# Pair sums of scan states by accumulating DMA, and silu of the first MLP as one ScalarE function

**Profile.** How to read it: one execution, slowest core, us unless ns; L and a number is a source line. 1 busy time by engine, 2 the same in 40 slices (tenths; PEclk the granted TensorE clock), 3 DMA queues, 4 the chain that set the end, 5 groups by cost and what they waited for, 6 DMA issues and landing times. The chain is left out here.

```text
span 514.3 us, 4913 instructions
## 1 busy us (share of the span) xinstructions
PE 471.9 (92%) x1360; PEld 248.6 (48%) x1360; DVE 399.4 (78%) x503; ACT 274.6 (53%) x435; POOL 308.9 (60%) x267
## 2 busy tenths in 40 slices
PE   4897995299999998999999998999999999999995
PEld 2332441154444443444444444355665566788883
DVE  2499999779998989988889998887898953444442
ACT  3883984244335623533272374368898734555541
POOL 0149998548885766735656875744687662455540
PEclk9979999759999999989999999899999999999998
DMA  7246865214472544215454522232243100100001
GB/s 215 78 166 238 239 216 182 73 61 136 153 187 78 155 113 145 73 54 157 148 150 117 171 84 80 83 95 90 86 149 116 61 0 0 41 1 1 0 0 42
DMA packets 34299, 54.43 MB, mean 106 GB/s; under 512 B 5528, under 2 KB 11336, under 8 KB 34272
## 3 DMA queue, kind: packets, MB, share of 16 engines
q1 hardware_dynamic: 34272, 54.12, 33.7%
HBM read 52.75 MB, written 1.34 MB: 105 GB/s over the span
## 5 line engine op out<-in xcount | busy, mean ns | idle before, releaser
L905 POOL TENSOR_TENSOR hC<-hs,Cs 128x512 f32<-128x512 f32 x128 | 197.7, 1559 | 77.2 <-DVE hs L1025 38.3
L1025 DVE TENSOR_TENSOR_SCAN hs<-dA,dBu 128x512 f32<-128x512 f32 x128 | 151.6, 1213 | 6.0
L755 ACT ACTIVATE dA<-delta,nA 128x510 f32<-128x510 f32 x128 | 87.0, 687 | 96.2 <-DVE hs L1025 95.8
L566 PE MATMUL Y<-hC,id_sb 128*128 128x512 f32 x256 | 123.1, 608 | 8.5 <-POOL hC L905 8.4
L644 PE MATMUL PB<-early,w_sb 128*128 128x512 f32 (+1 forms) x208 | 98.2, 617 | 3.5 <-DVE xT L1069 1.9
L648 PE MATMUL PB<-xT,wr 128*128 128x512 f32 x384 | 98.5, 405 | 2.2 <-DVE xT L1069 1.0
L1018 DVE TENSOR_TENSOR dBu<-du,Bs 128x1024 f32<-128x1024 f32 x64 | 91.8, 1435 | 1.8 <-DMA Bs<-rows 1.6
L648 PEld LDWEIGHTS PB<-xT,wr 128*128 128x128 f32 x384 | 71.5, 188 | 24.7 <-issue 7.3
L566 PEld LDWEIGHTS Y<-hC,id_sb 128*128 128x128 f32 x256 | 48.1, 193 | 72.0 <-issue 49.1
L678 PE MATMUL DN<-act_t,w_sb 128*128 128x512 f32 (+1 forms) x168 | 78.2, 595 | 1.0 <-issue 1.0
L644 PEld LDWEIGHTS PB<-early,w_sb 128*128 128x128 f32 (+1 forms) x208 | 39.5, 192 | 56.6 <-issue 51.6
(11 more groups left out here) (116 smaller groups left out, 425.5 us busy)
## 6 DMA issues: line engine op xcount, KB each, us to landing
Bs<-rows SPq DMA_DIRECT2D x64, 256.0 KB, 3.8
Cs<-rows SPq DMA_DIRECT2D x64, 256.0 KB, 3.9
cbs<-rows SPq DMA_DIRECT2D x8, 256.0 KB, 3.5
w_sb<-in_w1T SPq DMA_DIRECT2D x4, 396.0 KB, 6.0
w_sb<-in_w3T SPq DMA_DIRECT2D x4, 396.0 KB, 4.3
w_sb<-in_w2T SPq DMA_DIRECT2D x6, 256.0 KB, 3.8
x_sb<-in_x SPq DMA_DIRECT2D x1, 1024.0 KB, 8.3
pk<-in_pkG SPq DMA_DIRECT2D x4, 256.0 KB, 2.7
```

The costliest lines, as they stand in the source:

```text
L566: nc.tensor.matmul(Y[j][:, :], id_sb[:, :], hC[:, j, s % RC, :], start=False, stop=(n == DS - 1)).then_inc(y_done[j], 1)
L755: nc.scalar.activation(dA[j][:, :].rearrange("p (b l) -> p b l", b=HB)[:, :, 1:L], delta[:, ph % 2, j, :].rearrange("p (b l) -> p b l", b= ...
L905: nc.gpsimd.tensor_tensor(hC[:, j, s % RC, :], hs[:, s % RH, j, :], Cs[:, s % RBC, :], ALU.mult).then_inc(hc_ready, 1)
L1025: nc.vector.tensor_tensor_scan(hs[:, s % RH, j, :], dA[j][:, :], dBu[:, s % RU, j, :], 0.0, ALU.mult, ALU.add).then_inc(h_ready, 1)
```

**Timings so far.**

| | before |
| --- | --- |
| median of 3 executions | 516.16 us (515.08 to 516.26) |
| the profiled execution's own time | 516.05 us |
| its span in the profile | 514.3 us |
| TensorE (PE) busy | 471.9 us, 92% |
| VectorE (DVE) busy | 399.4 us, 78% |
| GpSimd (POOL) busy | 308.9 us, 60% |
| ScalarE (ACT) busy | 274.6 us, 53% |
| granted TensorE clock, mean | 0.966 |

**Task.**

```python
# state-space block, both layers
def step(state, inp):
    d, b, c, u = inp
    dA = jnp.exp(d[..., None] * A)
    state = state * dA + (d * u)[..., None] * b[:, None, :]
    y = jnp.einsum('bdn,bn->bd', state, c)        # sum over 16 states
    return (state, y)
y = y + D[None, :, None] * x
y = y * silu(z)
...
# MLP of layer 0: 8 experts (top 2) and a shared one, F = 176
h1 = jnp.einsum('th,efh->etf', x, we1)
h3 = jnp.einsum('th,efh->etf', x, we3)
act = jax.nn.silu(h1) * h3
routed = jnp.einsum('etf,ehf,te->th', act, we2, c)
# MLP of layer 1: gelu gate, 2048 wide, weights unpacked from 4 bits
```

**Change tried.** Within quarters 1, 2 and 3 the first 14 states are taken in pairs: GpSimd multiplies both states as before, then issues a DMA that adds the `hC` of the even state to that of the odd one (both channel halves at once), and TensorE sums only the odd one. The last two states of each quarter, and all of quarter 0, are summed as before. `hC` gets a fourth slot, and TensorE's sums lag the scans by three states instead of two. In the first MLP, ScalarE's Silu takes the place of Tanh, and the VectorE operation that finished silu is gone, with the factor 0.5 on the gain. `ORDER` is a new list of the same steps.

```diff
-LEAD, LAG = 2, 2
-RBC, RU, RH, RC = 3, 2, 2, 3
+LEAD, LAG = 2, 3
+RBC, RU, RH, RC = 3, 2, 2, 4
+PAIR_END = 14
-def paired(ph, j):
-    return False
+def paired(s):
+    ph, n = divmod(s, DS)
+    return ph in (1, 2, 3,) and n < PAIR_END
...
# TensorE, sum_state
-                if paired(ph, j):
+                if paired(s):
                     if n % 2 == 0:
                         return
-                    pe.wait_ge(pair_ready[j], pairs(s, j))
+                    pe.wait_ge(*pair_landed(s))
                 else:
                     pe.wait_ge(hc_ready, 2 * s + j + 1)
...
# TensorE, up: the bank of h1 is free
-                    h1, h3 = (s1_done, fi + 1), ...
+                    h1, h3 = (th_ready, fi + 1), ...
# ScalarE, tanh
-                    nc.scalar.activation(thf[0:rows, :], up1[0:rows, :], ACT.Tanh, scale=0.5).then_inc(th_ready, 1)
+                    nc.scalar.activation(thf[0:rows, :], up1[0:rows, :], ACT.Silu).then_inc(th_ready, 1)
# GpSimd, scan
-                if s >= RC:
-                    pool.wait_ge(y_done[j], sums(s - RC, j))
...
+                if s >= RC and paired(s - RC) and (s - RC) % 2 == 0:
+                    pool.wait_ge(*pair_landed(s - RC + 1))
+                elif s >= RC:
+                    pool.wait_ge(y_done[j], sums(s - RC))
...
-                if j == 1 and paired(ph, 0) and n % 2:
-                    pool.wait_ge(hc_ready, 2 * s + 1)
-                    nc.gpsimd.tensor_tensor(hC[:, 0, s % RC, :], hC[:, 0, s % RC, :], hC[:, 0, (s - 1) % RC, :],
-                                            ALU.add).then_inc(pair_ready[0], 1)
+                if j == 1 and paired(s) and n % 2:
+                    pool.wait_ge(hc_ready, 2 * s + 2)
+                    nc.gpsimd.dma_start(hC_of[s % RC], hC_of[(s - 1) % RC], accum_op=ALU.add).then_inc(pair_ready[(pairs(s) - 1) % 2], 16)
# VectorE
-            link(nc.vector.tensor_scalar(tg[:, 2:3], tg[:, 2:3], 0.5, None, ALU.mult))
...
                 dve.wait_ge(th_ready, fi + 1)
                 if k <= 2:
-                    nc.vector.scalar_tensor_tensor(thf[0:r, :], thf[0:r, :], 1.0, up1[0:r, :],
-                                                   ALU.add, ALU.mult).then_inc(s1_done, 1)
                     dve.wait_ge(h3_ready, fi + 1)
-                    dve.wait_ge(s1_done, fi + 1)
```

Of `ORDER`, three lines of before and the three that answer to them (`s20.1` is state 20, half 1; `up`, `tanh`, `mul`, `cb`, `down` are the steps of an MLP tile):

```diff
-up1.2 s20.0 s20.1 unpack0 tanh1.2 s21.0 s21.1 down1.1 mul1.2 cb1.2
-up1.3 tanh1.3 s22.0 down1.2 s22.1 mul1.3 cb1.3
-up1.4 s23.0 tanh1.4 s23.1 s24.0 p2.0 mul1.4 cb1.4 s24.1 s25.0
+up1.2 tanh1.2 s20.0 s20.1 mul1.2 cb1.2 s21.0
+up1.3 s21.1 tanh1.3 s22.0 s22.1 s23.0 s23.1 mul1.3 down1.1 cb1.3
+up1.4 s24.0 s24.1 down1.2 tanh1.4 s25.0 down1.3 mul1.4 p2.0 cb1.4 s25.1
```

More of the change, by code:

```diff
@@ L70, in first_tile, with sums, pairs @@
     return [0, 0, T0, 2 * T0, 2 * T0 + T1][k]
-def paired(ph, j):
-    return False
-def sums(s, j):
+def paired(s):
     ph, n = divmod(s, DS)
[L82 to L89, removed]
+    return ph in (1, 2, 3,) and n < PAIR_END
+def sums(s):
+    return sum(not paired(q) or q % 2 for q in range(s + 1))
+def pairs(s):
+    return sum(paired(q) and q % 2 for q in range(s + 1))
 def conv_halves(ph):
@@ L129 @@
 ORDER = """
[L130 to L135, removed]
@@ L136 @@
-up1.2 s20.0 s20.1 unpack0 tanh1.2 s21.0 s21.1 down1.1 mul1.2 cb1.2
-up1.3 tanh1.3 s22.0 down1.2 s22.1 mul1.3 cb1.3
-up1.4 s23.0 tanh1.4 s23.1 s24.0 p2.0 mul1.4 cb1.4 s24.1 s25.0
[L139 to L174, removed]
-up3.15 tanh3.15 mul3.15 split43
[L176 to L180, removed]
@@ L181 @@
-up4.5 tanh4.5 mul4.5 down4.4 split49 dsplit4.5
-up4.6 tanh4.6 mul4.6 split50 down4.5 dsplit4.6
-up4.7 down4.6 tanh4.7 mul4.7 split51 dsplit4.7
[L184 to L191, removed]
+i0.0 i0.1 c0.0 c0.1 i1.0 i1.1 z0.0 z0.1 p0.0 z0.2 z0.3 c1.0 c1.1 p0.1 p0.2 lead0 p1.0 s0.0 i2.0 s0.1 s1.0 p1.1
+   s1.1 s2.0 p1.2 s2.1 s3.0 s3.1 s4.0 s4.1 s5.0 s5.1 c2.0 i2.1 s6.0 s6.1 s7.0 s7.1 c2.1 s8.0 i3.0 s8.1 s9.0 s9.1
+   c3.0 s10.0 s10.1 s11.0 s11.1 s12.0 i3.1 s12.1 s13.0 s13.1 s14.0 s14.1 c3.1 lead1 s15.0 s15.1 gate0.0 gate0.1
+   gate0.2 gate0.3 s16.0 x1.0 s16.1 x1.1 s17.0 s17.1 x1.2 s18.0 x1.3
@@ new lines @@
+up1.0 tanh1.0 x1.4 s18.1 unpack0 s19.0 s19.1 mul1.0 cb1.0
+up1.1 z1.0 tanh1.1 down1.0 z1.1 z1.2 mul1.1 cb1.1
+up1.2 tanh1.2 s20.0 s20.1 mul1.2 cb1.2 s21.0
+up1.3 s21.1 tanh1.3 s22.0 s22.1 s23.0 s23.1 mul1.3 down1.1 cb1.3
+up1.4 s24.0 s24.1 down1.2 tanh1.4 s25.0 down1.3 mul1.4 p2.0 cb1.4 s25.1
+up1.5 tanh1.5 s26.0 mul1.5 p2.1 down1.4 deq0 cb1.5
+up1.6 tanh1.6 s26.1 s27.0 down1.5 s27.1 mul1.6 cb1.6
+up1.7 tanh1.7 z1.3 s28.0 s28.1 unpack1 p2.2 mul1.7 cb1.7
+up1.8 s29.0 tanh1.8 s29.1 s30.0 mul1.8 down1.6 down1.7 cb1.8 deq1
@@ new lines @@
+up1.9 tanh1.9 mul1.9 cb1.9 s30.1
+up1.10 tanh1.10 s31.0 s31.1 gate1.0 lead2 s32.0 s32.1 s33.0 down1.8 down1.9 gate1.1 mul1.10 gate1.2 cb1.10
+up1.11 gate1.3 tanh1.11 down1.10 s33.1 x2.0 s34.0 mul1.11 s34.1 x2.1
+up1.12 s35.0 s35.1 tanh1.12 s36.0 s36.1 s37.0 x2.2 down1.11 s37.1 mul1.12 x2.3
+up2.0 tanh2.0 mul2.0 unpack2 x2.4 cb2.0 down1.12 post1.0 post1.1 s38.0
+up2.1 tanh2.1 s38.1 s39.0 mul2.1 cb2.1 down2.0
+up2.2 tanh2.2 s39.1 s40.0 mul2.2 cb2.2 down2.1 deq2 p3.0
+up2.3 tanh2.3 mul2.3 cb2.3
+up2.4 tanh2.4 unpack4 s40.1 z2.0 z2.1 mul2.4 cb2.4 down2.2 down2.3 z2.2 s41.0 deq4
@@ new lines @@
+up2.5 tanh2.5 p3.1 mul2.5 cb2.5 s41.1 s42.0 s42.1
+up2.6 tanh2.6 unpack3 s43.0 mul2.6 cb2.6 down2.4 down2.5 deq3
+up2.7 tanh2.7 down2.6 s43.1 s44.0 p3.2 z2.3 mul2.7 cb2.7 s44.1
+up2.8 s45.0 s45.1 tanh2.8 down2.7 s46.0 s46.1 mul2.8 cb2.8
+up2.9 tanh2.9 s47.0 s47.1 mul2.9 cb2.9 gate2.0 lead3 s48.0 down2.8
+up2.10 tanh2.10 gate2.1 s48.1 s49.0 mul2.10 gate2.2 cb2.10
+up2.11 unpack8 tanh2.11 gate2.3 s49.1 x3.0 down2.9 down2.10 s50.0 s50.1 mul2.11 x3.1 split26
+up2.12 tanh2.12 s51.0 mul2.12 s51.1 s52.0 s52.1 s53.0 split27 s53.1 down2.11 down2.12 s54.0
@@ new lines @@
+up3.0 deq8 tanh3.0 mul3.0 post2.0 post2.1 split28
+up3.1 tanh3.1 unpack5 s54.1 down3.0 mul3.1 deq5 split29
+up3.2 tanh3.2 s55.0 unpack9 down3.1 down3.2 s55.1 mul3.2 split30
+up3.3 deq9 tanh3.3 mul3.3 split31
+up3.4 tanh3.4 s56.0 mul3.4 split32 s56.1 down3.3 z3.0 z3.1
+up3.5 down3.4 tanh3.5 unpack6 z3.2 mul3.5 deq6 split33
+up3.6 tanh3.6 s57.0 unpack10 s57.1 s58.0 s58.1 down3.5 mul3.6 down3.6 split34
+up3.7 deq10 tanh3.7 mul3.7 split35
+up3.8 tanh3.8 z3.3 s59.0 mul3.8 unpack7 s59.1 down3.7 deq7 down3.8 split36
@@ new lines @@
+up3.9 tanh3.9 mul3.9 split37
+up3.10 s60.0 s60.1 tanh3.10 down3.9 unpack11 s61.0 s61.1 mul3.10 deq11 split38
+up3.11 tanh3.11 mul3.11 split39 down3.10 s62.0 s62.1 s63.0 down3.11
+up3.12 s63.1 tanh3.12 gate3.0 mul3.12 split40 gate3.1
+up3.13 tanh3.13 mul3.13 split41 gate3.2
+up3.14 tanh3.14 mul3.14 down3.12 gate3.3 down3.13 down3.14 x4.0 x4.1 split42
+up3.15 tanh3.15 mul3.15 split43
+up4.0 tanh4.0 down3.15 mul4.0 post3.0 post3.1 split44 dsplit4.0
+up4.1 tanh4.1 mul4.1 split45 dsplit4.1 down4.0
+up4.2 tanh4.2 mul4.2 down4.1 split46 dsplit4.2
@@ new lines @@
+up4.3 tanh4.3 mul4.3 split47 down4.2 dsplit4.3
+up4.4 tanh4.4 mul4.4 split48 down4.3 dsplit4.4
+up4.5 tanh4.5 mul4.5 split49 down4.4 dsplit4.5
+up4.6 down4.5 tanh4.6 mul4.6 split50 dsplit4.6
+up4.7 down4.6 tanh4.7 mul4.7 split51 dsplit4.7
+up4.8 down4.7 tanh4.8 mul4.8 split52 dsplit4.8
+up4.9 tanh4.9 mul4.9 split53 down4.8 dsplit4.9
+up4.10 down4.9 tanh4.10 mul4.10 split54 dsplit4.10
+up4.11 tanh4.11 down4.10 mul4.11 split55 dsplit4.11
+up4.12 tanh4.12 mul4.12 split56 dsplit4.12 down4.11
+up4.13 tanh4.13 mul4.13 down4.12 split57 dsplit4.13
@@ L192 @@
+up4.14 tanh4.14 down4.13 mul4.14 dsplit4.14
+up4.15 tanh4.15 down4.14 down4.15 mul4.15 dsplit4.15 post4.0 post4.1
 """
@@ L225, in in_order @@
     assert at["inp", PH - 1, 1] < at["cb", 1, 0]
+    assert at["gate", PH - 1, 1] < at["dsplit", PH, 0]
     assert at["scan", 2 * DS, 1] < at["pre", 3, 1]
@@ L279, in flamingo_kernel @@
         low_sb = sb("low_sb", [P, E * E])
+        with nc.sbuf_tensor("hC_last", [P, NJ, HT], F32) as hC_last:
+            pass
         low_high = sb("low_high", [P, 2 * H + 2 * HT], F32R)
@@ L312, in flamingo_kernel @@
         hs = sb("hs", [P, RH, NJ, HT])
-        hC = sb("hC", [P, NJ, RC, HT])
+        hC = sb("hC", [P, NJ, RC - 1, HT])
+        hC_of = [hC[:, :, n, :] for n in range(RC - 1)]
+        hC_of.append(hC_last[:, :, :])
         stats = sb("stats", [P, NT, 6])
@@ L370, in flamingo_kernel @@
             g_ready gT_ready xg_done xnT_ready xT_ready xl_ready whi_ready wlo_ready vhi_ready vlo_ready ahi_ready alo_ready logit_ready er_ready c_ready cP_ready cT_ready
-            h1_ready h3_ready th_ready s1_done s2_done act0_ready act1_ready dn_first dn_done oT_ready oTT_ready
+            h1_ready h3_ready th_ready s2_done act0_ready act1_ready dn_first dn_done oT_ready oTT_ready
             xo_done pb_ready deq_done tg_ready A_ready dve_chain""".split()
@@ L377, in flamingo_kernel, with pair_landed @@
```

(41 more changed lines are left out.)

**Outcome.** The edit cost 4.7% of the run time.

| | before | after |
| --- | --- | --- |
| median of 4 executions | 515.62 us (513.78 to 516.26) | 538.70 us (536.33 to 541.17) |
| ratio, 95% interval | | 1.047 (1.0432 to 1.0508) |
| span of the profiled execution | 514.3 us | 536.3 us |
| TensorE busy | 471.9 us | 452.8 us |
| VectorE busy | 399.4 us | 413.2 us |

The account below looks back on a forecast made before the run. TensorE was taken to bound the scan stage, with VectorE close behind. With 38 us off TensorE, 17.5 off VectorE and packing at about 88%, the stage takes 277 us, 18 less: 498 us, range 482 to 515.

Parts of the forecast that it names:

- TensorE was busy for 87, 98 and 95% of three windows: Scan stage of quarters 1 to 3, about 95 to 390 us: TensorE's busy shares, from which it bounds the stage.
- TensorE is relieved of 42 matmuls, 38 us: In the scan stage, 14 of 16 states paired in three quarters; 0.9 us per matmul, TensorE's 280 us become about 242.
- VectorE is relieved of 17.5 us, from 262 to 244 in the stage: In the scan stage, the 26 operations that finish silu leave VectorE, whose 262 us become about 244.
- The accumulating DMAs have time to land; GpSimd has room: In the scan stage, 21 DMAs land in time: a state every 6.8 us, four slots, GpSimd busy 192 of 295 us.
- Up to two table loads per tile, 67 us on ScalarE: In the 26 silu tiles, up to two loads of 1.28 us each; ScalarE was busy for 151 of 295 us.
- The rival that was priced at 531 us: In the scan stage, loads and silu delay exponentials, VectorE idles; half hidden, stage about 310 us; slower had chance 0.15.
- Two engines at one level pack at 88%, for a gain of 18 us: In the scan stage, TensorE and VectorE packed at about 88% give 277 us, 18 less; at 95%, about 257.
- The new order was taken as neutral: The prediction has no term for the new order of steps and gives it no size.

**Why the prediction was wrong.**

The change took 42 identity matmuls off TensorE by adding pairs of scan states with 21 accumulating DMAs, took 26 operations off VectorE by a silu in one ScalarE function, and was forecast at 498 us (482 to 515). It measured 538.7 against 515.6, a ratio of 1.047.

**The main cause: the accumulating DMAs that GpSimd issues make VectorE stand.** With the 21 DMAs and the waits for them taken out (the even states left out of the sums, all else kept) the kernel took 511.5 us, 27.2 less than with them. VectorE was busy for 386.5 us instead of 413.2, 26.7 less with the same instructions, and its idle time stayed the same (123.1 us with the DMAs, 123.2 without). In the trace of the changed kernel, a GpSimd operation behind a DMA issue starts before the issue has ended, and the next one before that one has ended (184.31 to 186.04, then 185.54 to 187.26 us). A VectorE operation that reads from SBUF alone gets no turn between them: it stands for the whole run and counts as busy. The product `dBu`, 1.45 us in the median, took up to 4.52 us; before the change it never took more than 2.26. With a small fill on GpSimd behind each DMA and a wait for it, the DMAs all in place, the overlap and the long operations were gone, VectorE was back at 389.3 us, and the kernel took 525.2 us, 13.5 less. So it is the overlap behind the issue, and not the transfer, that makes VectorE stand; ending it gave back half of what the DMAs cost.

The Trainium skill's page "SBUF — State Buffer", section "SBUF: two separate sides", says that VectorE and GpSimd have one pair of ports in common, and that of a VectorE operation with two SBUF inputs and a GpSimd operation that reads SBUF the one that starts first holds the pair for its whole instruction. The collisions before the change agree: a `dBu` of 2.25 us, begun at 288.78, ended 1.08 us after the end of the GpSimd multiply of 1.27 us that had begun at 288.68. Behind a DMA issue the trace differs: the `dBu` of 4.52 us got no turn where one GpSimd instruction ended, and ended 1.09 us after the last of three.

Step by step:

- *TensorE was busy for 87, 98 and 95% of three windows.* The first figure is 86.69 us read as a share; of the window's 95 us it is 91%. The sum goes by the 280 us of all three and does not rest on it.
- *TensorE is relieved of 42 matmuls, 38 us.* The matmuls went: 84 records fewer (no sum's record was missing: 256 before, for 128 sums), and the sums' busy time fell from 123.1 to 86.2 us. But TensorE's own total fell by only 19 us. Its other matmuls took longer (the group `PB<-early,w_sb` 106.4 us instead of 98.2), at a mean granted clock of 0.936 instead of 0.966 (1 is the level of 2.4 GHz). With no DMAs at all, the 42 matmuls in or out made 24.6 us of TensorE's busy time (470.4 against 445.8) and 10.6 us of the kernel's.
- *VectorE is relieved of 17.5 us, from 262 to 244 in the stage.* This is the step that failed. The 26 operations went, but what stayed grew by 31 us (413.2 - 399.4 + 17.5): 17 us in `dBu`, 8 us in the first shift of the weight unpacking (461 to 1122 ns), the rest in smaller ones. From 98 us to the last scan VectorE's work rose from 282.6 to 295.9 us. The forecast took the durations of before as fixed, when an engine that gets in their way got new work.
- *The accumulating DMAs have time to land; GpSimd has room.* They landed in 6.7 us, and TensorE waited 5.2 us for two of them. An issue takes GpSimd 1.2 us, 26 us in all, and there was room. Room by busy share was the wrong question; the cost was what the issue did to the operations behind it, which the forecast put at nothing without a reason.
- *Up to two table loads per tile, 67 us on ScalarE.* There were 39 more loads, 50 us. With Tanh in Silu's place, which takes 44 loads away, the changed kernel took 534.9 us against 538.7, with overlapping intervals. The rival that was priced at 531 us, loads that hold up the scans, came near the measured time by luck: the run does not bear out its reason.
- *Two engines at one level pack at 88%, for a gain of 18 us.* Without DMAs and without the added loads the kernel took 510.0 us, a gain of 4.7. From 98 us to the last scan TensorE was then busy for 90%, near the forecast, but with 280 us of work where 38 off its 305 would be 267. So even with the costs gone this term was too large by 13 us; the mean granted clock there was 0.94 against 0.96, and how much of the 13 us that explains is not shown.
- *The new order was taken as neutral.* It stands in no term of the forecast. Silu and the new order with no state paired took 522.1 us, 7 us more than the kernel before beside it. The share of the order in that was not separated; that pairs alone in the old order took 541.4 us shows that it is not the main cause.

What stays open: 13.7 us between the kernel with emptied GpSimd (525.2) and the one without DMAs (511.5), of which 11 us are idle time of VectorE. Waits point to GpSimd's later products (ScalarE waited 25.1 us for them, against 15.4), but the fills, the issues' own time and the transfers are all in that kernel, and no run separates them.

**What to carry to other kernels.**

Before work is given to GpSimd, look at which VectorE operations meet it: list the shortest, median and longest duration of one VectorE instruction, and where the longest is nearly a GpSimd operation above the shortest (here 2.26 against 1.19 us, beside a multiply of 1.27), they collide already. A new GpSimd instruction, even one that only issues a DMA, is then priced by what it does to those, and not by GpSimd's busy share. When work is taken off the busiest engine and the next one is close behind, count on a part of it only: here TensorE was busy for 96% of the stretch and VectorE for 89%, and 42 matmuls off TensorE, forecast at 38 us, were worth 10.6 us with the DMAs left out.

**What the runs showed of the hardware.**

- An accumulating DMA of 512 KB from SBUF to SBUF, issued by GpSimd, holds GpSimd for 1.2 us and lands 6.7 us after its issue in the median (5.0 to 8.0; the changed kernel).
- In the profile of the changed kernel, operations that follow such an issue without a pause mostly overlap by 0.26 to 0.51 us (0.07 us at most in the kernel before), and a multiply mostly takes 1.5 to 1.7 us instead of 1.27, until GpSimd runs empty. `dBu` and `qy`, which read SBUF alone, stand for the whole run, `dBu` up to 3.3 us over its shortest time. A fill of 4 columns, 0.56 us, and a wait for it end that.
- The scans, which read one of their operands (`dA`) from PSUM, did not suffer: 1213 ns in the mean before, 1214 after.
- A table load takes 1.283 us, each of the 84 in the kernel after, and behind 66 of them the function follows within 0.012 us (start us, length us):

```profile
134.05 1.28 ACT L860 ACT_TABLE_LOAD   x1
...
135.34 0.60 ACT L860 ACTIVATE thf<-PB 128x512 f32<-128x512 f32 x1
```

The Trainium skill's page "ScalarE: Activation LUTs", section "What ACT_TABLE_LOAD costs", gives about 1283 ns for the load and about 1380 ns more for a drain. The load agrees; the drain is not there in this trace, where the load starts 0.02 us after the operation ahead of it (its end is at 134.03) and the function 0.01 us after the load's end.
